# Gated attention: chunks of 464 columns in place of 384, five to a key tile

**Trace summary.** The page is one execution under the profiler, slowest core; times in us unless marked ns, Lnnn a source line. Parts: engine busy times, 40 slices in busy tenths (PEclk is TensorE's granted clock), DMA queues, the critical chain, the costliest instruction groups (busy, mean ns, idle before and its releaser), DMA issues. The chain is left out here.

```text
span 10435.6 us, 164950 instructions
## 1 busy us (share of the span) xinstructions
PE 8031.3 (77%) x43764; PEld 3788.2 (36%) x43764; DVE 7004.7 (67%) x15202; ACT 4772.2 (46%) x10416; POOL 1694.1 (16%) x1484
## 2 busy tenths in 40 slices
PE   5856776776674799999999999833653999999995
PEld 2423332333442233333333333322443444444442
DVE  4768888886344688888888888668421666666652
ACT  0273333333222788888888888510265222222220
POOL 0006666664131000000000000021243000000000
PEclk9969999998885799999999999967855999999996
DMA  3145555554263011111111100131623443433325
GB/s 153 76 169 166 169 168 167 159 166 138 101 232 99 1 28 28 28 28 28 28 28 28 28 21 22 61 132 66 238 57 75 85 79 79 79 78 79 78 48 167
DMA packets 426363, 953.54 MB, mean 91 GB/s; under 512 B 140797, under 2 KB 269237, under 8 KB 393848
## 3 DMA queue, kind: packets, MB, share of 16 engines
q1 hardware_dynamic: 420632, 939.87, 31.2%
q10 hardware_dynamic: 5184, 7.08, 0.2%
HBM read 694.01 MB, written 252.72 MB: 91 GB/s over the span
## 5 line engine op out<-in xcount | busy, mean ns | idle before, releaser
L2347 DVE TENSOR_REDUCE at_nmax<-at_ps 128x384 f32 (+1 forms) x2592 | 1440.7, 556 | 494.0 <-PE at_ps L2177 478.8
L2278 ACT ACTIVATE at_junk<-at_ps,at_nmax 128x384 bf16<-128x384 f32 x2592 | 1511.6, 583 | 496.8 <-DVE at_nmax L2347 465.5
L2323 DVE SCALAR_TENSOR_TENSOR at_w<-at_ps,at_e 128x384 f32<-128x384 f32 x2592 | 1421.5, 549 | 35.5 <-PE at_ps L2177 29.7
L2275 ACT ACTIVATE at_e<-at_ps 128x384 f32<-128x384 f32 x2592 | 1255.6, 485 | 130.5 <-PE at_ps L2177 128.0
L2693 ACT ACTIVATE at_w<-at_ps 128x768 f32<-128x768 f32 x648 | 526.1, 812 | 1601.3 <-PE at_ps L2630 1601.3
L827 PE MATMUL ss_ps<-ss_read,ss_idn 128*128 128x512 f32 (+1 forms) x2304 | 921.4, 524 | 369.9 <-POOL ss_read L793 369.9
L793 POOL TENSOR_TENSOR ss_read<-ss_state,ss_cb 128x768 f32<-128x768 f32 x576 | 1042.5, 1810 | 281.8 <-DVE ss_state L922 187.8
L2730 DVE TENSOR_REDUCE at_nmax<-at_ps 128x1 f32<-128x384 f32 x1296 | 682.6, 555 | 582.7 <-PE at_ps L2608 523.8
L2177 PE MATMUL at_ps<-at_ka,at_qa 96*128 96x384 bf16 x2592 | 890.4, 344 | 228.8 <-ACT at_junk L2278 145.6
L866 ACT ACTIVATE ss_ps<-ss_dt,ss_a_rate 128x768 f32<-128x768 f32 x576 | 521.8, 906 | 1168.0 <-DVE ss_state L922 1156.7
L2177 PE MATMUL at_ps<-at_qa,at_ka 99*128 99x384 bf16 x2592 | 864.5, 334 | 83.1 <-ACT at_e L2275 58.4
(11 more groups left out here) (218 smaller groups left out, 13162.8 us busy)
## 6 DMA issues: line engine op xcount, KB each, us to landing
ss_cb<-c_rows SPq DMA_DIRECT2D x1152, 192.0 KB, 3.4
split<-ps_p SPq DMA_DIRECT2D x72, 576.0 KB, 6.1
gn_x<-x SPq DMA_DIRECT2D x12, 2304.0 KB, 19.2
plain<-ps_y SPq DMA_DIRECT2D x24, 1152.0 KB, 4.2
at_rel<-rel_h SPq DMA_DIRECT2D x108, 216.0 KB
xn<-gn_x SPq DMA_DIRECT2D x9, 2304.0 KB, 9.6
at_xs<-split SPq DMA_DIRECT2D x36, 576.0 KB
at_xs<-split SPq DMA_DIRECT2D x36, 432.0 KB
```

Source lines behind the costliest of these rows:

```text
L2275: act.activation(e[:, (NC * k + c) % EB, :], bank(SCORE_B, c), ACT.Exp).then_inc(s_keys_exped, 1)
L2278: act.activation(junk[:, c % NA, :], bank(SCORE_A, c), ACT.Exp, bias=nmax[:, ta + k, c:c + 1], accum_out=zsum[:, ta + k, c:c + 1]).then_in ...
L2323: dve.scalar_tensor_tensor(w[:, k, c * SW:(c + 1) * SW], bank(GATE, c), 1.0, e[:, (NC * k + c) % EB, :], ALU.mult, ALU.mult, accum_out=dpa ...
L2347: dve.tensor_reduce(nmax[:, ta + k, c:c + 1], bank(SCORE_A, c), AX.X, ALU.max, negate=True).then_inc(s_max_taken, 1)
```

**Old kernel.**

| | before |
|---|---|
| median of the runs | 10442.65 us |
| profiled execution, its own time | 10437.45 us |
| span of the profiled execution | 10435.6 us |
| TensorE matmul busy | 8031.3 us (77%) |
| VectorE busy | 7004.7 us (67%) |
| ScalarE busy | 4772.2 us (46%) |
| largest-score reduction (L2347) | 2592 of 556 ns |
| gate times exponential (L2323) | 2592 of 549 ns |
| exponential of the scores (L2278) | 2592 of 583 ns |
| exponential of the turned scores (L2275) | 2592 of 485 ns |

**Reference program.**

```python
qkv = x.reshape(b, n, c) @ W_qkv
...
attn = softmax(einsum('bhnd,bhmd->bhnm', q, k) * scale, axis=-1)
gw = softmax(einsum('bhnd,hmd->bhnm', q, gp) / t, axis=-1)
group_weight = einsum('bhnm,bhkm->bhnk', gw, gw)
attn = attn * group_weight
attn = attn / (attn.sum(axis=2, keepdims=True) + 1e-08)   # over the queries
out = einsum('bhnm,bhmd->bhnd', attn, v)
```

**Modification.** The chunk width goes from 384 to 464, so 2304 columns are four chunks of 464 and one of 448. The bank of a chunk is taken from its number within a pair of tiles, `(NC * k + c) % 2`, and the ring of exponentials has five places in place of four. The other waits and places in the order keep their text, with `NC` now 5.

```diff
-    SW = 384
-    NC = L // SW
+    SW = 464
+    chunks = spans(L, SW)
+    NC = len(chunks)
...
-    EB = 4
+    EB = NC
...
-        def bank(first, c):
-            return ps[:, first[c % len(first)], 0:SW]
+        def bank(first, k, c):
+
+            return ps[:, first[(NC * k + c) % len(first)], 0:chunks[c][1]]
+
+        def part(c):
+            return slice(chunks[c][0], chunks[c][0] + chunks[c][1])
...
-                                     ops[rhs][0:rows, buf, c * SW:(c + 1) * SW], start=start, stop=stop)
+                                     ops[rhs][0:rows, buf, part(c)], start=start, stop=stop)
...
                         for c in range(NC):
                             if b:
-                                keys(b, tb + k, c)
+                                keys(b, tb + k, k, c)
                             if a:
-                                score(a, ta + k, c)
+                                score(a, ta + k, k, c)
 
                             if b and c:
-                                weights(b, tb + k, c - 1)
+                                weights(b, tb + k, k, c - 1)
                             elif b and not first:
-                                weights(b, tb + (k - 1), NC - 1)
+                                weights(b, tb + (k - 1), 1 - k, NC - 1)
...
-                                act.activation(junk[:, c % NA, :], bank(SCORE_A, c), ACT.Exp,
+                                act.activation(junk[:, (NC * k + c) % NA, 0:chunks[c][1]], bank(SCORE_A, k, c), ACT.Exp,
...
-                    dve.scalar_tensor_tensor(w[:, k, c * SW:(c + 1) * SW], bank(GATE, c), 1.0,
-                                             e[:, (NC * k + c) % EB, :], ALU.mult, ALU.mult,
+                    dve.scalar_tensor_tensor(w[:, k, part(c)], bank(GATE, k, c), 1.0,
+                                             e[:, (NC * k + c) % EB, 0:chunks[c][1]], ALU.mult, ALU.mult,
```

More of the change, by code:

```diff
@@ L2185, in begin, with score, keys, weights @@
                         pe.sem_inc(s_begun, 1)
-                def score(h, t, c):
+                def score(h, t, k_, c):
                     pe.wait_ge(s_exped, CHUNKS * h.n + NC * t + (c + 1))
                     for n, (q, k, rows) in enumerate(score_sets):
-                        last = product(bank(SCORE_A, c), q, k, rows, h.buf, t, c, n == 0, n == len(score_sets) - 1)
+                        last = product(bank(SCORE_A, k_, c), q, k, rows, h.buf, t, c, n == 0, n == len(score_sets) - 1)
                     last.then_inc(s_scored, 1)
-                def keys(h, t, c):
+                def keys(h, t, k_, c):
                     pe.wait_ge(s_keys_exped, CHUNKS * h.n + NC * t + (c + 1))
                     for n, (q, k, rows) in enumerate(score_sets):
-                        last = product(bank(SCORE_B, c), k, q, rows + (3 if n == 0 else 0), h.buf, t, c, n == 0,
+                        last = product(bank(SCORE_B, k_, c), k, q, rows + (3 if n == 0 else 0), h.buf, t, c, n == 0,
                                        n == len(score_sets) - 1)
                     last.then_inc(s_keys_scored, 1)
-                def weights(h, t, c):
+                def weights(h, t, k, c):
                     pe.wait_ge(s_weighted, CHUNKS * h.n + NC * t + (c + 5 - len(GATE)))
-                    product(bank(GATE, c), gate[1], gate[0], gate[2], h.buf, t, c, True, True).then_inc(s_gate, 1)
+                    product(bank(GATE, k, c), gate[1], gate[0], gate[2], h.buf, t, c, True, True).then_inc(s_gate, 1)
                 def values(h, t, k, o, start=False, stop=False):
@@ L2249, in flush @@
                 def flush(two):
-                    weights(two, QT - 1, NC - 1)
+                    weights(two, QT - 1, 1, NC - 1)
                     for o in range(NO):
@@ L2274, in pair @@
                                 act.wait_ge(s_weighted, n_b + (c + 1))
-                                act.activation(e[:, (NC * k + c) % EB, :], bank(SCORE_B, c), ACT.Exp).then_inc(s_keys_exped, 1)
+                                act.activation(e[:, (NC * k + c) % EB, 0:chunks[c][1]], bank(SCORE_B, k, c), ACT.Exp).then_inc(s_keys_exped, 1)
                             if a:
                                 act.wait_ge(s_max_taken, CHUNKS * a.n + NC * (ta + k) + (c + 1))
-                                act.activation(junk[:, c % NA, :], bank(SCORE_A, c), ACT.Exp,
+                                act.activation(junk[:, (NC * k + c) % NA, 0:chunks[c][1]], bank(SCORE_A, k, c), ACT.Exp,
                                                bias=nmax[:, ta + k, c:c + 1],
@@ L2346, in pair @@
                                 dve.wait_ge(s_scored, CHUNKS * a.n + NC * (ta + k) + (c + 1))
-                                dve.tensor_reduce(nmax[:, ta + k, c:c + 1], bank(SCORE_A, c), AX.X, ALU.max,
+                                dve.tensor_reduce(nmax[:, ta + k, c:c + 1], bank(SCORE_A, k, c), AX.X, ALU.max,
                                                   negate=True).then_inc(s_max_taken, 1)
```

**Effect.** New time over old: 1.0254, so slower.

The changed kernel takes 10702.82 us (median of four runs, 10694.28 to 10726.18); beside it the kernel before took 10441.39 us (10437.97 to 10445.35). The ratio is 1.0254, with a 95% interval of 1.0236 to 1.0272: 2.5% slower, by about 261 us. The profiled execution after has a span of 10706.8 us against 10435.6.

What follows compares the result with a forecast made beforehand. No engine was taken as always busy: VectorE bounds chunks 0 to 2, TensorE the last, and TensorE waits in chunk 3. Steady tiles +239 us, scores-alone tiles -10, opening tiles -3: net about +226, 10670 us, range 10590 to 10750.

Steps and rivals of the forecast that it cites:

- chunks 0 to 2, bound by VectorE: First three chunks of a steady gated-attention key tile: 3.09 us before, now 3.59, from 6 x 0.083 us more on VectorE.
- chunk 3, TensorE stands for the scaled values: Fourth chunk of the tile: TensorE waits for VectorE's reduction and scaling before the first value group, 2.57 us in sum.
- last chunk, bound by TensorE: Fifth chunk of the tile: 1.54 us before, 1.71 now, from five passes each 0.034 us longer.
- tile: One steady key tile of the gated attention: 7.87 us against 7.25 before, +0.62 per tile.
- A lower TensorE clock from the new stall: TensorE in the gated attention: a reduced clock would push the time above the forecast's centre; no size given.
- about 385 have both halves of the work and a value group behind them: Of 24 x 18 gated-attention tiles, about 385 each pay the steady tile's +0.62 us: +239 us.
- About 24 tiles with scores alone gain some 0.4 us each: Gated-attention tiles with scores alone get quicker from their shorter loop: -10 us in all.
- The rival: Scaling early enough, no wait in chunk 3: chunk 1.71 us, tile 7.01, -98 us, 10345; over 0.2% faster given 0.06.

**Why the prediction was right, and which terms were off.**

**The cause.** The kernel got slower because the value products moved one chunk closer to the scaling that feeds them. They are issued in the last two chunks of the next tile; with five chunks in place of six the first group falls into chunk 3, where VectorE reduces that chunk before it scales. TensorE comes to the value products in the order of its program and stood 0.88 us (0.97 in some tiles) for the scaled values in each steady tile, which took 7.72 us in place of 7.24. That is most of the 261 us: heads at full clock grew by 9.14 us each. This is shown from both sides: with the scaling put one chunk sooner in the changed kernel the tile fell to 6.78 us and the kernel to 10258.33 us, and with the value groups alone moved to chunks 3 and 4 of six the old kernel rose to 10921.74 us. Scaling one chunk sooner gains nothing by itself: in the old kernel, with six chunks, it gave 10450.04 us.

**The forecast.** It said 10670 us, 10590 to 10750, and slower with a chance of 0.90; measured were 10702.82. Its steps, by the timeline of the kernel after:

| step | forecast | measured |
|---|---|---|
| chunks 0 to 2, bound by VectorE | 3.59 us | 3.47 (5802.08 to 5805.55) |
| chunk 3, TensorE stands for the scaled values | 2.57 us | 2.54 (5805.55 to 5808.09) |
| last chunk, bound by TensorE | 1.71 us | 1.71 (5808.09 to 5809.80) |
| tile | 7.87 us | 7.72 |

The mechanism and the length of the stall were right. That the total came within 33 us is in part luck: one term was too large, and others that the sum left at nothing made up for it.

- *"Chunks 0 to 2, bound by VectorE: before 3.09 us ... now 3.59"* was too long by 0.12 us. It added 0.167 us to each of three chunks, as if VectorE had been the limit throughout. But chunk 2's reduction had begun 0.11 us after the accumulator read ahead of it, where chunk 3's begins together with it; now it begins 0.02 us after, so the slack took up part of the growth:

```profile
5753.53 0.55 DVE L2347 TENSOR_REDUCE at_nmax<-at_ps 128x384 f32 x1
...
5754.56 0.08 DVE L2323 DVE_READ_ACCUMULATOR at_w<-at_ps,at_e 128x1 f32 x1
5754.67 0.56 DVE L2347 TENSOR_REDUCE at_nmax<-at_ps 128x384 f32 x1
```

These are rows of before; after, the two stand at 5804.36 and 5804.38. The step from chunk 1's reduction to chunk 2's went from 1.14 to 1.21 us, by 0.07 and not 0.167. Over some 385 tiles the tile's 0.15 us are about 58 us too much.
- *"A lower TensorE clock from the new stall would push the time above my centre"* was named but not put into the sum. It was real: 256 us at 1.2 GHz where 89 us were before, between the first and the last output copy. Heads at full clock take 143.53 us after and 134.39 before, +9.14; over 21 heads that is 192 us. The two last stretches, with less work in them, add 12. The stretch from the first output copy to the last grew by 268 us, so 64 are left to the clock (an estimate by difference). Filling the stall with three useless passes gave back 54 us in the median and 69 us between the first and the last output copy, while the tile stayed 7.72 us.
- *"about 385 have both halves of the work and a value group behind them"* prices every such tile as a steady one and the tiles without scores at nothing. Seventeen steady tiles account for 8.16 of the 9.14 us by which a head at full clock grew; the other 0.98 lie mostly in its last tiles, about 20 us over 21 heads. The last head, which has no scores beside it, grew from 88.44 to 93.53 us at full clock (output copies at 6643.07 and 6731.51 before, 6906.16 and 6999.69 after), 5 us that the sum leaves out.
- *"About 24 tiles with scores alone gain some 0.4 us each"*, -10 us, was right: they took 157.2 us where they took 168.3, 11 less.

With 58 off, and 64, 20 and 5 added, the forecast's +226 becomes about +257, against 261 in the medians.

The Trainium skill, "TensorE: Matmul & The Clock Gate", section "What's actually happening", says that the low rate is the default and that activity releases it. The traces agree: 256 us at the lower level with the stall, 65 with the same stall filled, 102 with it removed. The same page of the Trainium skill, section "Terms", prices a throttled stretch at half its length. By that the 191 us less would be worth an estimated 96 us. The runs show 69 between the same two points, about 0.36 us for each: here the price is lower. Why was not measured; part of the low-clock time may fall where TensorE waits anyway, and the three passes have a small cost of their own (the last two stretches took 225.1 us with them and 222.1 without).

**The rival.** That the scaling would come early enough, with 10345 us, was given little chance, rightly as to the kernel as it was. Its sum, 7.01 us a tile, was even cautious: with the scaling made early in the changed kernel the tile took 6.78 us. There the value group starts 0.23 us ahead of chunk 3's reduction, and chunk 3 costs 1.48 us and not 1.71.

**The ring and the banks.** Five exponentials in a ring and banks counted through a pair of tiles brought no wait of their own on VectorE: with the scaling early, VectorE stands in the steady tile only behind the value groups (0.28 and 0.53 us).

**What to carry to other kernels.**

Work that is placed by the number of a chunk moves when the count of chunks changes: before a loop is made shorter, list what stands in its numbered slots on every engine, and check that a producer's slot still lies a full step ahead of its consumer's. Here moving the producer one slot turned 2.5% slower into 1.8% faster than the kernel before. One period read from the rows of two engines prices the steady part: the tile came out within 0.15 us of 7.72. The ends of the loop want a price of their own, here about 25 us. Where a change adds idle time to TensorE, price the clock with it, by comparing like stretches at either level in the trace.

**What the runs showed of the hardware.**

- With a stall of 0.88 to 0.97 us in each tile of 7.72 us the lower clock held longer, but only near the end of a head, where it fell in the kernel before too; the steady tiles, with the same stall, kept the full clock. 18 of 21 heads had it, 14 of them for 13.7 to 17.1 us (about 150.2 us a head), and 3 had none and took 143.5 us. Before, 15 of 21 had it, none for more than 10.2 us. With the stall filled by making one gate product four times over, 12 of 21 had it, none for more than 10.2 us.
- The idle time before an instruction on TensorE can name a releaser that costs nothing. In the kernel before, the weight loads of the value groups are listed as waiting for the scaled values; with the scaling a whole chunk earlier in that kernel the same 0.26 us from the start of the gate product to that of the value group stayed, and the second value group, which waits for nothing, shows 0.25 us (5757.98 to 5758.23). So it is a cost of the step from one to the other and not a wait for the values.
- A bf16 pass went from start to start in 0.197 us at 464 columns (five from 5801.97 to 5802.95 in the kernel after, 0.98 us). The Trainium skill, "TensorE: Matmul & The Clock Gate", section "Wait — 56ns, not 53.3ns?", gives columns over 2.4 GHz plus 2.5 ns, which is an estimated 0.196; the trace agrees.
